# Deformable sampling on GpSimd: loop written out, doubled lists and tables, products made column by column

### Which function is being tuned?

```python
def _dcn(h, woff, boff, w2, b2):
    off = conv3x3(h, woff) + boff
    o = off[:, :18].reshape(B, 9, 2, H, W)
    mask = sigmoid(off[:, 18:])
    y = o[:, :, 0] + base_y
    x = o[:, :, 1] + base_x
    samp = _bilinear(h, y, x) * mask[:, None]   # four corners: gather(..) * (wy * wx)
    return einsum('bckhw,ock->bohw', samp, w2) + b2
```

### What was edited?

The loop over iterations 5 to 7 is written out. Table, index list, `wt1`, `ay` and `wq` exist twice and alternate by image; the second `wq` lies on weights that are read only at the start, and `gg` and `u0` now share memory with `wt0` and `rr`. The list `ix` is made in one copy, no longer in two halves. GpSimd no longer waits for a tile's gathers before it goes on to the next tile, and it makes the fourth corner product one column at a time, one ahead of each gather. The wait of the offsets copy for the products of the image before moves to `wt1` and goes back two images.

```diff
-    ("carry", 3, 0, 1), ("turn", 0, 1, 1), ("index", 3, 1, 1), ("maxima", 1, 0, 2), ("conv1", 0, 0, 2), ("resize", 2, 0, 1),
+    ("carry", 3, 0, 1), ("turn", 0, 1, 1), ("maxima", 1, 0, 2), ("conv1", 0, 0, 2), ("resize", 2, 0, 1),
...
-        gg = sb("gg", [128, T, 18])
-        u0 = sb("u0", [128, T, 18])
-        wt1 = sb("wt1", [128, T, 18])
+        u0 = rr
+        wt1 = [sb(f"wt1{n}", [128, T, 18]) for n in range(2)]
         wt0 = sb("wt0", [128, T, 18])
+        gg = wt0
         ixf = sb("ixf", [128, T, 9])
-        ix = sb("ix", [128, T * 9], U32)
+        ix = [sb(f"ix{n}", [128, T * 9], U32) for n in range(2)]
         em = sb("em", [128, T, 9])
-        ay = sb("ay", [128, 2, T, 9])
-        wq = sb("wq", [128, T, 9, 4])
+        ay = [sb(f"ay{n}", [128, 2, T, 9]) for n in range(2)]
+        wq = [sb("wq", [128, T, 9, 4])[:], w("pwS").rearrange("p (t k g) -> p t k g", t=T, k=9)]
...
+        tables = [table, nc.dram_tensor("quad_table_odd", (QT * QP, 128), F32, kind="Internal").ap()]
...
-            for i in range(LAST_LAG + 1):
-                iteration(i)
-            with eng.Fori(LAST_LAG + 1, B) as i:
-                iteration(i)
-            for i in range(B, B + LAST_LAG):
+            for i in range(B + LAST_LAG):
                 iteration(i)
...
                     sp.wait_ge(S["quads_sb"], 3 * b + 3)
-                    if b:
+                    if b >= 2:
                         for t in range(T):
-                            sp.wait_ge(gathered[t], 144 * b)
-                    sp.dma_start(table.rearrange("(t p) c -> p t c", p=QP), quads).then_inc(S["table_in"], 16)
+                            sp.wait_ge(gathered[t], 144 * (b - 1))
+                    sp.dma_start(tables[b % 2].rearrange("(t p) c -> p t c", p=QP), quads).then_inc(S["table_in"], 16)
...
                 wait(pool, "table_in", 16 * b + 16)
-                wait(pool, "ix_sb", 2 * b + 1)
+                wait(pool, "ix_sb", b + 1)
                 wait(pool, "wq_sb", 3 * b + 3)
                 for t in range(T):
-                    if t == 4:
-                        wait(pool, "ix_sb", 2 * b + 2)
                     wait(pool, "sm_sb", T * (b - 1) + t + 1)
-                    if t:
-                        pool.wait_ge(gathered[t - 1], 144 * b + 144)
-                    nc.gpsimd.tensor_tensor(wq[:, t, :, 3], ay[:, 1, t], wt1[:, t, 1:18:2], ALU.mult).then_inc(S["wq3_sb"], 1)
                     for k in range(NT):
-                        pool.indirect_dma_start(G[:, t, k, :], None, table, bass.IndirectOffsetOnAxis(
-                            ap=ix[:, NT * t + k:NT * t + k + 1], axis=0)).then_inc(gathered[t], 16)
+                        m = nc.gpsimd.tensor_tensor(wq[b % 2][:, t, k, 3:4], ay[b % 2][:, 1, t, k:k + 1],
+                                                    wt1[b % 2][:, t, 2 * k + 1:2 * k + 2], ALU.mult)
+                        if k == NT - 1:
+                            m.then_inc(S["wq3_sb"], 1)
+                        pool.indirect_dma_start(G[:, t, k, :], None, tables[b % 2], bass.IndirectOffsetOnAxis(
+                            ap=ix[b % 2][:, NT * t + k:NT * t + k + 1], axis=0)).then_inc(gathered[t], 16)
...
                 wait(dve, "offT_ps", b + 1)
-                wait(dve, "wq3_sb", T * b)
                 v.tensor_copy(offT[:].rearrange("p a b -> p (a b)"), PT[:, 0:T * 27]).then_inc(S["offT_sb"], 1)
...
-                v.tensor_tensor(wt1[:], uu[:], u0[:], ALU.subtract).then_inc(S["wt1_sb"], 1)
+                wait(dve, "wq3_sb", T * (b - 1))
+                w1, a = wt1[b % 2], ay[b % 2]
+                v.tensor_tensor(w1[:], uu[:], u0[:], ALU.subtract).then_inc(S["wt1_sb"], 1)
                 wait(dve, "wt1_sb", b + 1)
                 m = 3 * b
-                v.tensor_scalar(wt0[:], wt1[:], -1.0, 1.0, ALU.mult, ALU.add).then_inc(S["wq_sb"], 1)
+                v.tensor_scalar(wt0[:], w1[:], -1.0, 1.0, ALU.mult, ALU.add).then_inc(S["wq_sb"], 1)
                 wait(dve, "em_sb", b + 1)
                 wait(dve, "wq_sb", m + 1)
-                v.tensor_tensor(ay[:, 0], wt0[:, :, 0:18:2], em[:], ALU.mult).then_inc(S["wq_sb"], 1)
-                v.tensor_tensor(ay[:, 1], wt1[:, :, 0:18:2], em[:], ALU.mult).then_inc(S["wq_sb"], 1)
-
-            def index(b, burst):
-                if burst == 0:
-                    wait(dve, "ixs", 8 * b + 8)
-                tiles = slice(4 * burst, 4 * burst + 4)
-                if not (isinstance(b, int) and b == 0):
-                    for t in range(4 * burst, 4 * burst + 4):
-                        dve.wait_ge(gathered[t], 144 * b)
-                v.tensor_copy(ix[:, 36 * burst:36 * burst + 36], ixf[:, tiles, :].rearrange("p a b -> p (a b)"))\
-                    .then_inc(S["ix_sb"], 1)
+                v.tensor_tensor(a[:, 0], wt0[:, :, 0:18:2], em[:], ALU.mult).then_inc(S["wq_sb"], 1)
+                v.tensor_tensor(a[:, 1], w1[:, :, 0:18:2], em[:], ALU.mult).then_inc(S["wq_sb"], 1)
+
+            def index(b, _):
+                wait(dve, "ixs", 8 * b + 8)
+                v.tensor_copy(ix[b % 2][:], ixf[:].rearrange("p a b -> p (a b)")).then_inc(S["ix_sb"], 1)
 
             def corners(b, _):
                 wait(dve, "wq_sb", 3 * b + 3)
                 for g in range(3):
-                    wx = (wt0, wt1)[g % 2]
-                    v.tensor_tensor(wq[:, :, :, g], ay[:, g // 2], wx[:, :, 1:18:2], ALU.mult).then_inc(S["corner_sb"], 1)
+                    wx = (wt0, wt1[b % 2])[g % 2]
+                    v.tensor_tensor(wq[b % 2][:, :, :, g], ay[b % 2][:, g // 2], wx[:, :, 1:18:2], ALU.mult)\
+                        .then_inc(S["corner_sb"], 1)
 
...
-                v.tensor_tensor(Gt, Gt, wq[:, t].unsqueeze(3).to_broadcast([128, 9, 4, CB]), ALU.mult).then_inc(S["gw_sb"], 1)
+                v.tensor_tensor(Gt, Gt, wq[b % 2][:, t].unsqueeze(3).to_broadcast([128, 9, 4, CB]), ALU.mult).then_inc(S["gw_sb"], 1)
```

### What does the profiler show before the change?

The page is one execution under the profiler, slowest core; times in us unless marked ns, Lnnn a source line. Parts: engine busy times, 40 slices in busy tenths (PEclk is TensorE's granted clock), DMA queues, the critical chain, the costliest instruction groups (busy, mean ns, idle before and its releaser), DMA issues.

```text
span 1377.0 us, 11351 instructions
## 1 busy us (share of the span) xinstructions
PE 988.7 (72%) x3526; PEld 553.7 (40%) x3526; DVE 632.7 (46%) x1277; ACT 489.1 (36%) x942; POOL 606.8 (44%) x656
## 2 busy tenths in 40 slices
PE   4798988987879696978698779887897673351102
PEld 3565565454436452545355434553453221010000
DVE  4235256145726572557255643565257246032111
ACT  3142363535444443353336234534444333010000
POOL 3000000162656254634555265626556655656662
PEclk9699997996989788988899679969995775655555
DMA  3000000131232322232223122312222323322221
GB/s 125 8 24 0 16 16 0 41 59 18 42 51 40 69 35 52 41 75 29 42 49 81 17 40 48 57 29 42 50 54 39 43 50 56 40 49 54 39 38 33
DMA packets 31387, 58.22 MB, mean 42 GB/s; under 512 B 9697, under 2 KB 18801, under 8 KB 31089
## 3 DMA queue, kind: packets, MB, share of 16 engines
q0 software_dynamic: 18432, 37.79, 19.1%
q1 hardware_dynamic: 12912, 19.92, 4.3%
HBM read 48.88 MB, written 8.79 MB: 42 GB/s over the span
## 4 chain that ended last, share of the span: by engine, by line
PE 31%; POOL 24%; issue 13%; DMA 12%; DVE 10%; ACT 7%; another core or an unknown queue 3%; POOLq 0%; DVEq 0%; ACTq 0%; SPq 0%
POOL G L301 23%; PE PD L315 11%; DMA G<-quad_table,ix 10%; PE PC L452 4%; ACT Y L654 2%; PE PA L413 1%; PE PC L426 1%; DMA quad_table<-work 1%; PE PA L463 1%; POOL wq L299 1%; PE PD L371 1%; PE PS L558 1%; DVE kvt L869 1%; PE PA L473 1%
## 5 line engine op out<-in xcount | busy, mean ns | idle before, releaser
L301 POOL DMA_INDIRECT G<-quad_table,ix x576 | 570.9, 991 | 175.9 <-issue 173.3
L299 POOL TENSOR_TENSOR wq<-ay,wt 128x9 f32<-128x9 f32 x64 | 24.4, 381 | 572.2 <-DMA quad_table<-work 290.2
L315 PE MATMUL PD<-attn,c 128*128 128x512 f32 x864 | 263.0, 448 | 7.2 <-DVE attn L885 5.5
L315 PEld LDWEIGHTS PD<-attn,c 128*128 128x128 f32 x864 | 170.2, 207 | 88.7 <-issue 40.1
L1088 DVE TENSOR_TENSOR G<-G,wq 128x1152 f32<-128x1152 f32 x64 | 86.6, 1354 | 96.6 <-DMA G<-quad_table,ix 82.7
L552 PE MATMUL PS<-wt,sm 128*96 128x128 f32 x192 | 40.1, 327 | 118.5 <-DVE sm L1094 116.4
L452 PE MATMUL PC<-E,f1T 128*32 128x512 f32 x256 | 114.3, 609 | 0.0
L743 ACT ACTIVATE sT<-PS 96x384 f32<-96x384 f32 x64 | 31.1, 486 | 184.6 <-PE PS L552 179.9
L540 PE MATMUL PT<-wt,S 128*102 128x128 f32 x88 | 18.3, 340 | 98.3 <-DVE offT L1035 97.6
L552 PEld LDWEIGHTS PS<-wt,sm 128*96 128x96 f32 x192 | 24.5, 148 | 146.7 <-issue 138.0
L717 ACT ACTIVATE S<-PT,bnb,bns 32x512 f32<-32x512 f32 x64 | 49.5, 773 | 93.6 <-PE PT L513 78.1
(11 more groups left out here) (217 smaller groups left out, 1592.7 us busy)
## 6 DMA issues: line engine op xcount, KB each, us to landing
G<-quad_table,ix POOLq DMA_INDIRECT x576
quad_table<-work SPq DMA_DIRECT2D x8, 561.0 KB
xin<-in_x SPq DMA_DIRECT2D x8, 512.0 KB
xres<-in_x SPq DMA_DIRECT2D x8, 512.0 KB
out_x<-res SPq DMA_DIRECT2D x8, 512.0 KB
wt<-in_weights SPq DMA_DIRECT2D x1, 1334.0 KB, 6.4
G<-in_convs SPq DMA_DIRECT2D x1, 1152.0 KB, 8.9
G<-in_convs SPq DMA_DIRECT2D x1, 192.0 KB, 6.5
```

Source lines behind the costliest of these rows:

```text
L301: pool.indirect_dma_start(G[:, t, k, :], None, table, bass.IndirectOffsetOnAxis(ap=ix[:, NT * t + k:NT * t + k + 1], axis=0)).then_inc(gat ...
L315: m = mm(out, lhsT(i), rhs(j), start=start and n == 0, stop=stop and n == 2)
```

### How long did it take before?

| | |
|---|---|
| median of 3 runs | 1380.92 us (1376.7 to 1381.04) |
| profiled execution, its span | 1378.8 us, 1377.0 us |
| busy: PE, DVE, POOL, ACT | 988.7 (72%), 632.7 (46%), 606.8 (44%), 489.1 (36%) us |
| chain that ended last | PE 31%, POOL 24%, issue 13%, DMA 12%, DVE 10% |
| 576 gathers on GpSimd (L301) | 570.9 us, mean 991 ns; 175.9 us idle before them, 173.3 us of it issue |
| 64 products on GpSimd (L299), the first at 267.0 us | 24.4 us, mean 381 ns; 572.2 us idle before them |
| waits of these products | for the table 290.2 us, for gathers 134.4, for `ix` 119.8, for `sm` 27.8 |

### What was expected?

TensorE was taken to bound the middle and GpSimd alone the kernel from 987 us on. Sixth table at about 930 us, three images of 119 us and 22 us give 1,309, stated as 1,305 us; range 1,230 to 1,395 us.

### What happened to the run time?

The kernel now needs 8.1% more time.

The change makes the kernel slower: 1494.88 us (median of 10 runs, 1478.14 to 1501.54) against 1379.48 us before, a ratio of 1.0814 with a 95% interval of 1.077 to 1.0857. The profiled execution spans 1496.1 us.

What follows compares the result with a forecast made beforehand.

Steps and rivals of the forecast that it cites:

- GpSimd's 2.7 us rest per tile: On GpSimd after each tile's nine gathers, until the last has landed; the change was said to remove these 2.7 us.
- TensorE's period in the middle: Images before 987 us: TensorE sets about 145 us per image, 134 us without its stall.
- The gain in the middle: Five images times 11.3 us saved on TensorE, bringing the sixth table from 987 to about 930 us.
- The stall of TensorE on the offsets copy: TensorE stands still about 11.3 us per image while VectorE's offsets copy waits for GpSimd's last tile; the change removes it.
- The price of a gather with a column ahead: On GpSimd, gather plus product: 1.65 us taken, 119 us per image of 72; 1.24 us before, 1.45 to 1.93 possible.
- the forecast 379: From the sixth image to the end: three images of 119 us plus 22 us of landing and finishing.
- the sum's 1,309 us: End of the kernel: about 930 us, then three images of 119 us and 22 us; stated as 1,305 us.
- The strongest counter-case: Products and gathers fully in line: GpSimd binds from 267.0 us at 1.93 us each, giving 1,401 us; slower had chance 0.15.

### Why was the prediction wrong?

The main cause: taking out GpSimd's wait for the gathers of the tile before. While GpSimd starts gathers in an unbroken row, ScalarE and VectorE see late that TensorE's matmuls are done, up to 47 us late. The time that they stood idle for this rose from 56 to 384 us, and with them stood the engines that wait for their results. With only these waits put back into the changed kernel, it took 1337.5 us instead of 1494.9, 0.9727 of the kernel before; with only these waits taken out of the kernel before, that took 1562.3 us instead of 1375.5.

- **The step that failed** is the removal of GpSimd's 2.7 us rest per tile: the prediction took the rest for a pure loss to GpSimd, and TensorE's period in the middle, 134 us, for something that unbroken gathers leave alone. The rest was what kept the other engines going. A product of TensorE that ends at 855.13 us, 55 us into a row, is seen by two engines at 863.88 us; with the rests put back the same step takes 0.04 us. In the first 25 us of the changed kernel's first five rows 2 of 43 such signals came over 1 us late, and after 50 us all 39. No signal sent without a gather in the 5 us before came more than 0.015 us late. The Trainium skill, "Perfetto Trace Analysis", section "Per-engine timelines", says that TensorE's profiled end is an estimate from the instruction's size, and that the signal goes out only after PSUM has acknowledged the writes. The trace agrees with that end as long as no gather runs, to 0.015 us; in the rows it shows TensorE done long before the others can go on. Which of the two, the end or the signal, is late there stays open. In one row TensorE's own products were held up too, starting 1.39 to 2.13 us apart with no wait between them.
- **The gain in the middle had the wrong sign.** The stall of TensorE on the offsets copy did go (11.3 us per image before, 0.5 after), as predicted. But the period of an image, forecast to fall from 145 to 134 us, rose to 174 us, and the sixth image's gathers began at 1149 us, not at about 930. That is 219 us too late. With the rests back the period was 132 us and the sixth image began at 926 us: with the rests kept, the gain in the middle was there.
- **The price of a gather with a column ahead** was put at 1.65 us, with 1.93 us as the danger. It is 1.35 us: most of the product runs in the 0.30 us that were idle between gathers. From the sixth image on, the kernel took 347 us and not the forecast 379. These 32 us are the other term that was off, and they went the other way: 219 - 32 = 187 us, the distance from the sum's 1,309 us to the span of 1496.1.
- **The strongest counter-case was the wrong one.** It named products and gathers in line on GpSimd at 1.93 us; GpSimd was idle 71 us per image in the middle. The columns even helped: with the product made for a whole tile again, and still no rests, gathers came every 1.25 us and the kernel took 1658.6 us. That it is the spacing that helps is likely and not shown.
- **The written-out loop is not to blame.** The kernel before with nothing but its loop written out took 0.9976 of its time (0.9949 to 1.0002). The Trainium skill, "Runtime: NRT & Kernel Launch", section "Instruction fetch mechanics", says that fetching code in sequence is mostly hidden and that taken branches break it; this run agrees with the first half, and a gain from dropping the branch is within its interval.
- **What a rest has to be.** Seven small products without use, 2.7 us between two gathers and no wait for a landing, served as well as the rests: 1314.9 us. So neither an idle GpSimd nor a wait for the landing is needed, only a break in the starting of gathers. Whether a shorter one, that leaves gathers under way, would do is open: in 52 of 56 such pauses the last packet had been moved before the next gather began. With a wait ahead of every second tile, rows of about 24 us, the kernel took 1272.7 us, the fastest of all: short delays cost little, and each wait costs GpSimd time.

Not settled is where in the chip the signals are held, how long a row may be (only rows of one, two, four and eight or more tiles were measured), and what work of TensorE the delay needs: in the changed kernel's last row, 326 us long, only 4 of 61 signals came over 1 us late.

### What carries over to other kernels?

A wait that looks useless to the engine that makes it may be what lets the others run: before taking it out, look at what the other engines do in those microseconds. When many engines wait at once in "remote", "issue" or an unknown queue on a one-core kernel, compare the end of the producer's row with the start of its readers, and look for what the gathering engine does at that time. Where rows of indirect gathers run beside a busy TensorE, try breaking them, by a wait or by other work, and measure how many breaks are best: here 1494.9 us with none, 1337.5 us with one ahead of every tile and 1272.7 us with one ahead of every second.

### What was not expected of the hardware?

- In rows of indirect gathers that GpSimd starts every 1.25 to 1.35 us, the signals of TensorE come late: within 0.015 us without gathers, up to 47.3 us in the changed kernel's first row of 72. Signals of ScalarE and VectorE stay within 0.013 us. The delay has no record of its own; it shows as waits without a releaser.
- The gathers themselves are hardly held up: in the kernel after, a tile's last packet was done 1.8 to 3.1 us after its last gather in 60 of 64 tiles, and 5.2 us at the most.
- A break of some 3 us in the starting of gathers after every nine, filled with work or not, is enough to bring the signals back: 10 to 11 us of idle time behind late ones instead of 384.
- A long row is not enough: the last row of the kernel after, 216 gathers, delayed no signal by more than 2.7 us.
- With a small product between two gathers, 1.35 instead of 1.25 us per gather, the kernel with unbroken rows took 164 us less.
